# Second norm in another order with early shared expert products, and modulation blocks as TensorE's weights

### Which function is being tuned?

```python
mod = (silu(c) @ wmod).reshape(4, 6, 1, 2048)        # wmod: 2048 x 12288
sa, ca, ga, sb, cb, gb = (mod[:, i] for i in range(6))
ga = (2 * (ga >= 0) - 1) * maximum(abs(ga), 0.25)    # gb the same
h = layernorm(x) * (1 + ca) + sa
x = x + ga * attention(h)     # rope, random features sin/cos, per-token mix over heads, @ Wo.T + bo
h = layernorm(x) * (1 + cb) + sb
scores = sigmoid(h @ gate_w.T)                       # two of eight experts for each token
routed = sum over the two of score-scaled (silu(r @ w1[e].T) * (r @ w3[e].T)) @ w2[e].T
shared = silu(h @ sw1.T) * (h @ sw3.T) @ sw2.T
x = x + gb * (routed + shared)
```

### What does the change do?

Modulation: a block's 128x128 pieces become the weights and the vector `scol` the moving column, so a block gives four columns of 128 instead of a row of 512. Rows 2 to 5 of the modulation are worked on as 128x16 columns once for each row instead of for each block, turned by one transpose and stored. Block 6 of the projection weights (queries) gets a place of its own and is loaded after modulation block 17; block 7 is loaded after modulation block 21 was used, ahead of blocks 22 and 23. Second norm: the tiles come in the order 2, 3, 0, 1, 4 to 7, and a tile's work is spread over more steps (statistics at p, scaling and shift at p + 1, transposes at p + 2, gate at p + 3). The first six products of the shared expert go into steps 96 to 98; its weights get five places, and the first three of w13p are loaded earlier.

```diff
-NORM_STEP = {78: 0, 80: 1, 82: 2, 84: 3, 86: 4, 89: 5, 92: 6, 96: 7}
-LAST = 99
+NORM_SEQ = [2, 3, 0, 1, 4, 5, 6, 7]
+NORM_STEP = {77: 0, 79: 1, 81: 2, 83: 3, 85: 4, 88: 5, 92: 6, 96: 7}
+LAST = 100
...
-def wo_done(t):
-
-    return 12 + t + 1 if t < 4 else 16 + 4 * (t - 4) + 4
+def wo_done(m):
+
+    return 13 + m if m < 4 else 16 + 4 * (m - 4) + 4
...
+def xbuf(t):
+
+    return t if t < 4 else NORM_SEQ[t - 4]
...
+S1_UNITS = [(0, 0), (1, 0), (2, 0), (0, 1), (1, 1), (2, 1)] + [(hc, h) for hc in range(3, 8) for h in range(2)]
+S1_EARLY = {96: [0, 1], 97: [2, 3], 98: [4, 5]}
...
         slot_q = {i: rsb[:, j * 8192:(j + 1) * 8192] for i, j in ((2, 0), (3, 1), (5, 3))}
+        slot_q[6] = r3b[:, 8192:16384]
...
-        sw = [big(163840 + 8192 * i, 8192, BF16) for i in range(3)]
+        sw = [big(o, 8192, BF16) for o in (163840, 172032, 180224, 147456, 155648)]
...
-                  (slot_s[0], ld_s[0], 12), (slot_s[1], ld_s[1], 14)]
+                  (slot_q[6], ld_q[6], 1), (slot_s[0], ld_s[0], 12)]
...
             load_blk(g, 4)
-            for i in (16, 17, 18):
+            for i in (16, 17):
                 load_mod(g, i)
+            load_blk(g, 6)
+            load_mod(g, 18)
             g.wait_ge(u_mm, 32)
             load_blk(g, 5)
             for i in (19, 20, 21):
                 load_mod(g, i)
             g.wait_ge(mod_mm, 21)
-            load_blk(g, 6)
+            load_blk(g, 7)
             for i in (22, 23):
                 load_mod(g, i)
             g.wait_ge(mod_mm, 24)
-            load_blk(g, 7)
-            g.wait_ge(u_mm, 56)
             load_wo(g, 0)
+            g.wait_ge(u_mm, 48)
...
+                if p == 92:
+                    g.wait_ge(xn_a, 20)
+                    g.wait_ge(x1_st[2], 32)
+                    load_shared(g, 0)
+                if p == 95:
+                    g.wait_ge(xn_a, 24)
+                    g.wait_ge(x1_st[3], 32)
+                    load_shared(g, 1)
                 if p == 96:
                     g.wait_ge(wo_mm, 32)
-                    for hc in range(3):
+                    for hc in range(2, 5):
                         load_shared(g, hc)
-                if p in NORM_STEP:
-                    pool_h2(g, NORM_STEP[p])
+                if p - 1 in NORM_STEP:
+                    pool_h2(g, NORM_STEP[p - 1])
...
-            load_shared(g, 3)
-            for i in range(4):
-                g.wait_ge(x1_st[i], 32)
+            load_first(g, 0)
+            load_first(g, 1)
             g.wait_ge(y1_v, 32)
...
             load_shared(g, 7)
-            load_first(g, 0)
+            load_first(g, 2)
...
-        def pe_mod_col(t, i):
...
-            for kc in range(NIC):
-                ins = t.matmul(P[i % 2], scol[:, kc:kc + 1].broadcast_to([128, 128]),
-                               slot_s[half][:, kc * 512:(kc + 1) * 512],
-                               start=(kc == 0), stop=(kc == NIC - 1))
-            ins.then_inc(mod_mm, 1)
+        def pe_mod(t, i):
             half, nth = mod_at(i)
             t.wait_ge(ld_s[half], 16 * nth)
...
+            dst = mod_bank(i)
+            for c in range(4):
+                for kc in range(NIC):
+                    o = kc * 512 + c * 128
+                    ins = t.matmul(dst[:, c:c + 1], slot_s[half][:, o:o + 128], scol[:, kc:kc + 1],
+                                   start=(kc == 0), stop=(kc == NIC - 1))
             ins.then_inc(mod_mm, 1)
-        def pe_mod_row(t, i):
...
-                ins = t.matmul(P[7][0:1, :], scol[:, kc:kc + 1],
-                               slot_s[half][:, kc * 512:(kc + 1) * 512],
...
+        def pe_mod_turn(t, g):
+            t.wait_ge(row_v, row_ops(g + 1) - 1)
+            t.transpose(P[7][0:16, 128:256], mcol, identf[:]).then_inc(row_tr, 1)
...
         def tensor_experts(t):
-            t.wait_ge(t2_ev, 16)
-            t.wait_ge(wo_v, 32)
             pe_rank(t)
             eoff = []
-            for k in range(32):
+            for k in range(6, 32):
                 pe_shared1(t, k)
...
             for p in range(LAST):
...
-                    pe_mod_row(t, MOD_STEP[p])
-                if p - 1 in NORM_STEP:
-                    pe_ln2(t, NORM_STEP[p - 1])
+                    i = MOD_STEP[p]
+                    pe_mod(t, i)
+                if p - 1 in MOD_STEP and MOD_STEP[p - 1] % 4 == 3:
+                    pe_mod_turn(t, (MOD_STEP[p - 1] - 8) // 4)
+                if p - 3 in NORM_STEP:
+                    pe_gate(t, NORM_STEP[p - 3])
+                for k in S1_EARLY.get(p, []):
+                    pe_shared1(t, k)
                 if p - 2 in NORM_STEP:
-                    pe_gate(t, NORM_STEP[p - 2])
+                    pe_ln2(t, NORM_STEP[p - 2])
             tensor_experts(t)
...
         def scalar_prog(s):
...
+                if p - 1 in NORM_STEP:
+                    act_ln2(s, NORM_STEP[p - 1])
                 if p in NORM_STEP:
-                    n = NORM_STEP[p]
-                    act_ln2(s, n)
-                if p - 1 in NORM_STEP:
-                    act_t2(s, NORM_STEP[p - 1])
+                    m = NORM_STEP[p]
+                    act_sqrt(s, m, 8 * NORM_SEQ[m], 64 + 8 * m + 6)
...
+                if p - 2 in NORM_STEP:
+                    act_t2(s, NORM_STEP[p - 2])
...
         def vector_prog(v):
...
+                if p - 1 in NORM_STEP:
+                    m = NORM_STEP[p - 1]
+                    dve_rstd(v, 8 * NORM_SEQ[m], 64 + 8 * m, 8 + m + 1)
                 if STEPS <= p < STEPS + 32:
                     dve_wo(v, p - STEPS)
+                if p - 1 in NORM_STEP:
+                    dve_scale2(v, NORM_STEP[p - 1])
                 if p in NORM_STEP:
                     dve_ln2(v, NORM_STEP[p])
```

More of the change, by code:

```diff
@@ L161, in wo_tile, with row_ops @@
 def wo_tile(w):
+    if w < 12:
+        return w % 4, w // 4
     if w < 16:
-        return w % 4, w // 4
+        return NORM_SEQ[w - 12], 3
     return 4 + (w - 16) // 4, (w - 16) % 4
-def wo_done(t):
-    return 12 + t + 1 if t < 4 else 16 + 4 * (t - 4) + 4
[L173 to L183, removed]
+def wo_done(m):
+    return 13 + m if m < 4 else 16 + 4 * (m - 4) + 4
+def xbuf(t):
+    return t if t < 4 else NORM_SEQ[t - 4]
+def row_ops(g):
+    return sum((5, 2, 2, 5)[:g])
+RING = [188416, 192512, 159744, 49152, 53248, 57344, 61440, 0, 4096, 8192, 12288,
         163840, 167936, 172032, 176128, 180224, 184320, 16384, 20480]
@@ L202, in first_items, with s1_done @@
     return sorted(items)
+def s1_done(hc):
+    return 2 * S1_UNITS.index((hc, 1)) + 2
 def blocks_of(q):
@@ L346, in _build @@
         tabs_ld = sem("tabs_ld")
-        sw_ld = [sem("sw_ld%d" % i) for i in range(3)]
+        sw_ld = [sem("sw_ld%d" % i) for i in range(5)]
         s1_mm = sem("s1_mm")
@@ L534, in sync_prog @@
             s.dma_start(sb, dmod[3:4, :].broadcast_to([128, D])).then_inc(cbs_ld, 16)
[L535 to L545, removed]
+            for m, t in enumerate(NORM_SEQ):
+                x = xbuf(t)
+                s.wait_ge(x_add, wo_done(m))
+                s.dma_start(x1d[t * 128:(t + 1) * 128, :], x1s[x]).then_inc(x1_st[x], 16)
+                if m < 4:
+                    s.wait_ge(xn_a, 4 * (m + 1))
+                    s.wait_ge(x1_st[x], 16)
+                    s.dma_start(x1s[x], dram["xown"][(m + 4) * 128:(m + 5) * 128, :]
+                                ).then_inc(x1_ld[x], 16)
+                put_h2(s, m)
             sync_experts(s)
@@ L913, in pe_wo @@
             tile, ob = wo_tile(w)
-            if w < 16 and tile == 0:
-                t.wait_ge(ld_wo[ob], 16 * (13, 15, 1, 1)[ob])
+            if w in (0, 4, 8, 12):
+                t.wait_ge(ld_wo[ob], 16 * (14, 13, 1, 1)[ob])
             if w == 0:
@@ L974, in pe_shared1 @@
             n, which = divmod(k, 2)
[L975 to L978, removed]
+            hc, half = S1_UNITS[n]
+            slot, nth = sw_at(hc)
+            if which == 0 and half == 0:
+                t.wait_ge(sw_ld[slot], 16 * nth)
+            if half == 1:
+                t.wait_ge(t2_ev, 16)
+            if n < 2:
+                t.wait_ge(t2_ev, 8)
+                t.wait_ge(o_ev, 32)
+                t.wait_ge(wo_v, 31 + n)
+            else:
                 t.wait_ge(s1_h, n - 1)
-            bank = P[3 * which + n % 2]
+            bank = P[6 * which + n % 2]
             for ic in range(NIC):
                 o = which * 2048 + ic * 128
-                ins = t.matmul(bank, sw[hc % 3][:, o:o + 128],
+                ins = t.matmul(bank, sw[slot][:, o:o + 128],
                                h2T[:, ic * 1024 + half * 512:ic * 1024 + half * 512 + 512],
@@ L1299, in scalar_experts @@
         def scalar_experts(s):
[L1300 to L1305 removed]
+            s.wait_ge(h2_p, 32)
+            for k in range(6, 32):
                 if k % 2 == 0:
[L1307 to L1310 removed]
+                    act_shared1(s, k // 2)
                 if k >= FIRST_GATHER:
@@ L1328, in scalar_experts, with dve_stats @@
```

(44 more changed lines are left out.)

225 lines of the change are left out of this document (117 added, 108 removed).

### What did one profiled run look like?

How to read it: one execution, slowest core, us unless ns; L and a number is a source line. 1 busy time by engine, 2 the same in 40 slices (tenths; PEclk the granted TensorE clock), 3 DMA queues, 4 the chain that set the end, 5 groups by cost and what they waited for, 6 DMA issues and landing times.

```text
span 2033.2 us, 25857 instructions; the slowest of 8 cores (1992.0 to 2033.2 us)
## 1 busy us (share of the span) xinstructions
PE 1412.6 (69%) x7837; PEld 732.5 (36%) x7837; DVE 558.5 (27%) x1053; ACT 420.2 (21%) x741; POOL 331.4 (16%) x417
## 2 busy tenths in 40 slices
PE   0646988897766874647995988889894445638483
PEld 0422322332232332323553666666663122213131
DVE  1622666521444534332120111111110001203144
ACT  0421334320133222220220221122221111101110
POOL 1000000000000234334121111011111142303230
PEclk9867888998877987777996999999997677868696
DMA  9799866499924433142769889999979958796865
GB/s 193 169 159 170 152 115 114 84 156 168 130 47 110 99 114 120 77 115 57 154 153 184 145 152 162 161 153 152 164 136 183 207 123 193 194 178 201 206 188 171
DMA packets 78584, 300.43 MB, mean 148 GB/s; under 512 B 20696, under 2 KB 21080, under 8 KB 64512
## 3 DMA queue, kind: packets, MB, share of 16 engines
q0 software_dynamic: 42272, 218.35, 59.0%
q1 hardware_dynamic: 36192, 80.45, 13.7%
HBM read 443.91 MB, written 51.66 MB: 244 GB/s over the span
## 4 chain that ended last, share of the span: by engine, by line
PE 39%; DMA 31%; DVE 11%; issue 9%; another core or an unknown queue 4%; ACT 3%; POOL 2%; SPq 1%; DVEq 0%; ACTq 0%; POOLq 0%
DMA BIG<-w13p 12%; PE pb L1026 10%; PE pb L882 7%; PE pb L983 6%; PE pb L930 5%; DMA BIG<-x1d 5%; DMA BIG<-w2p 4%; DMA BIG<-wmod 3%; PE pb L824 3%; DMA out<-BIG 2%; DMA ebc<-ebias 2%; DVE SM L1418 2%; DMA dmod<-SM 1%; DVE bst L1334 1%
## 5 line engine op out<-in xcount | busy, mean ns | idle before, releaser
L1026 PE MATMUL pb<-BIG 128*128 x2944 | 398.7, 276 | 57.6 <-DMA BIG<-w13p 55.7
L1026 PEld LDWEIGHTS pb<-BIG 128*128 128x128 bf16 x2944 | 286.1, 97 | 157.9 <-issue 80.5
L882 PE MATMUL pb<-BIG 128*128 128x512 bf16 x1024 | 256.6, 406 | 17.1 <-DMA BIG<-wqt 12.8
L1063 PE MATMUL pb<-BIG 128*128 x644 | 173.2, 407 | 133.5 <-DMA BIG<-w2p 114.1
L1543 DVE SCALAR_TENSOR_TENSOR SM<-pb,SM 128x128 bf16<-128x128 f32 x184 | 56.5, 347 | 411.9 <-ACT SM L1285 365.2
L882 PEld LDWEIGHTS pb<-BIG 128*128 128x128 bf16 x1024 | 100.5, 103 | 152.0 <-issue 59.9
L1063 PEld LDWEIGHTS pb<-BIG 128*128 128x128 bf16 x644 | 66.6, 103 | 226.5 <-issue 162.1
L748 POOL DMA_INDIRECT yd<-BIG,SM x92 | 92.8, 1009 | 322.7 <-ACT BIG L1328 299.1
L930 PE MATMUL pb<-BIG 128*128 128x512 bf16 x512 | 130.7, 409 | 8.1 <-DMA SM<-bo 8.1
L1328 ACT COPY BIG<-pb 128x512 f32<-128x512 f32 x92 | 52.7, 587 | 374.8 <-PE pb L1063 247.8
L1556 DVE TENSOR_TENSOR BIG<-pb,BIG 128x512 f32<-128x512 f32 x32 | 22.1, 692 | 385.0 <-PE pb L1079 175.3
(11 more groups left out here) (160 smaller groups left out, 1376.9 us busy)
## 6 DMA issues: line engine op xcount, KB each, us to landing
BIG<-w13p POOLq DMA_DIRECT2D x128, 512.0 KB, 20.9
BIG<-wmod POOLq DMA_DIRECT2D x24, 2048.0 KB, 19.3
BIG<-w2p POOLq DMA_DIRECT2D x32, 1024.0 KB, 32.4
BIG<-yd SPq DMA_DIRECT2D x64, 256.0 KB
BIG<-xin SPq DMA_DIRECT2D x8, 1024.0 KB, 34.4
BIG<-wqt POOLq DMA_DIRECT2D x4, 2048.0 KB, 21.8
BIG<-wot POOLq DMA_DIRECT2D x4, 2048.0 KB, 19.2
BIG<-xown SPq DMA_DIRECT2D x8, 1024.0 KB, 5.0
```

Of the source, the lines that this page charges most:

```text
L882: ins = t.matmul(P[p % 2], lhs, rhs, start=(ic == 0), stop=(not is_v and ic == NIC - 1))
L1026: ins = t.matmul(P[q % 6][:, 256 * h:256 * h + 256], xgT(j)[:, ic * 128:(ic + 1) * 128], BIG[:, RING[r]:RING[r] + 4096][:, bass.ds(expert_ ...
L1063: ins = t.matmul(P[m % 5].rearrange("p (h x) -> p h x", h=2), hTr[hc][:, j * 128:(j + 1) * 128], wv[:, :, bass.ds(expert_at(t, i, eoff, j, ...
```

### How long did it take before?

| | us |
|---|---|
| median of 3 runs (lowest, highest) | 2036.13 (2025.36, 2038.64) |
| the profiled execution's own time | 2034.83 |
| its span on the slowest core, core 5 | 2033.2 |
| spans of the eight cores | 1992.0 to 2033.2 |
| TensorE matmuls busy | 1412.6 (69%) |
| TensorE weight loads busy (overlap the matmuls) | 732.5 |
| VectorE, ScalarE, GpSimd busy | 558.5, 420.2, 331.4 |

### What happened to the run time?

The kernel now needs 2.9% less time.

The changed kernel takes 1978.45 us (median of 4 runs) beside 2037.39 us for the kernel before: the ratio is 0.971, with a 95% interval from 0.964 to 0.978, so 59 us less. The profiled execution has spans from 1941.7 to 1974.0 us on the eight cores (1992.0 to 2033.2 before).

What follows compares the result with a forecast made beforehand. TensorE was taken to set the pace up to the routed experts, with short transfer waits and a small-step chain in the second norm. Terms 20 + 5 + 12 + 40 + 18 + 5 = 100 us, 90 taken: 1946 us, range 1905 to 1990.

Steps and rivals of the forecast that it cites:

- The last column block before the first projection: Before the first projection: the last modulation block's product, now in one-column form, gets shorter; 5 us gained.
- Modulation blocks between the projections: Between projections: 16 blocks as weight load and one-column pairs, about 2.3 us each, 29 us less; 20 us counted for transfers.
- query blocks loaded earlier: Projections: the 12.8 us wait for wqt goes because the last two query blocks are loaded earlier; 12 us gained.
- the wait for modulation blocks stays as it was: Projections: TensorE's wait for modulation blocks, 11.1 us, was to stay unchanged.
- Second norm: Norm's transposes: one more output tile before them takes about half of each wait, 8 times 5, 40 us gained.
- First six shared products: Shared expert's first products move into the norm's remaining wait: 18 us of 23, since gathers may be late for the transposes.
- Two more slabs of w13p early: Start of the routed experts: two more weight slabs there early take about 5 of the 18.2 us wait for w13p.
- The rival to the other side: Pairs cost 98 ns, adding 53 us over 24 blocks; norm gains nothing; about 2064 us; slower by over 1% given 0.03.

### Why the prediction had the direction right and the gain half again too large

The prediction was 1946 us, with 1905 to 1990 as its range; 1978 us were measured. The kernel before took 2037 us, so 90 us were expected and 59 came. The gain has three sources that runs showed: the second norm's work spread over more steps (21 us), the shorter modulation products together with earlier query blocks (22 us), and a shorter way to the first projection (16 us). The main cause of the missing gain is the fourth thing in the change, the early shared products: they were forecast to bring 18 us and cost some 6. Stage lengths below are differences of medians over the eight cores, from one execution of each kernel.

**The last column block before the first projection, forecast as 5 us: 16 us.** The prediction counted only the last block's own product, and that part was right: 6.1 us before and 1.9 after on core 4. It did not see that the last block also arrives 13 us earlier. TensorE's timeline on core 4, kernel before and changed kernel:

```profile
168.38 6.12 PE L814 MATMUL pb<-BIG,scol 128*128 128x512 bf16 x16 [19.96 <-DMA BIG<-wmod]
```

```profile
155.55 1.85 PE L850 MATMUL pb<-scol,BIG 128*128 128x1 bf16 x64 [23.11 <-DMA BIG<-wmod]
```

Each load of a modulation block waits for the product two blocks back. In the kernel before those products took 4.1 to 4.9 us each between the first norm's transposes, and the DMA engines were busy only 0.74 of the time from 50 to 107 us; with one-column products of 1.8 us they are at 0.93, and the whole stage, which ends with the last block's arrival, ends earlier. With the products of blocks 0 to 7 computed three times, and nothing else changed, the first projection came at 185 us instead of 160; part of that are pauses which the long products brought with them (last section). This term was the prediction's one large error on the low side.

**Modulation blocks between the projections, 20 us, and query blocks loaded earlier, 12 us: 22 us together instead of 32.** The price of a block was near: its 64 pairs of a weight load and a one-column product took 1.8 us (28.8 us for 16 blocks), where 2.3 had been worked out from the gate's pairs, and on core 4 66.5 us of product time became 28.8. The Trainium skill gives a floor of about 25 ns between the starts of small matmuls ("TensorE: Matmul & The Clock Gate", section "Back-to-back issue gap"); the trace's 28 ns a pair, weight load included, lies just above it, so the two agree. Of the 29 us that it had worked out for the blocks the prediction counted 20, because of the transfers; the 12 us for the query blocks it counted in full. The other kernels with this stage unchanged read 2 to 6 us less than the changed one, so the gain is 22 to 28 us. What took the rest back:

- The transfers. With the query blocks put back in their old places the stage took 457 us, beside 453 in the changed kernel and 447 to 451 in others that keep the new places: 4 to 10 us, not 12, and nothing that the whole kernel's time shows (ratio 0.971 either way). TensorE's waits show it: 12.4 us for wqt and 7.2 for modulation blocks with the old places, none and 16.7 with the new ones. The wait for wqt went, as forecast; that the wait for modulation blocks stays as it was did not hold.
- The values' way through DRAM, which the prediction did not have. The last value product ends at about 462 us in the changed kernel on core 4; the eight loads that bring the values back in another order are issued from 483 to 524 us, and TensorE, which now comes to the first score-value product at 517 us instead of 560, waits 16.7 us. The sync queue of the changed kernel, core 4:

```profile
438.04 24.99 SPq L530 DMA_DIRECT2D vscr<-BIG  x7
483.14 40.48 SPq L540 DMA_DIRECT2D BIG<-vscr  x8
```

  In the kernel before these loads were issued from 511.7 to 536.4 us, before TensorE needed them; no wait. Computing blocks 8 to 23 twice added 14 us to the stage for some 26 us of work, and on core 4 no wait for the values was left.
- TensorE's clock. The same 1024 projection matmuls took 249.2 us before and 267.7 after on core 4, with a granted clock of 0.90 and 0.85; on the other cores 8 to 17 us more than before. TensorE's timeline of the changed kernel and then of the one before, core 4:

```profile
480.46 1.85 PE L850 MATMUL pb<-scol,BIG 128*128 128x1 bf16 x64 [7.32 <-DMA BIG<-wmod]
482.17 5.93 PE L912 MATMUL pb<-BIG 128*128 128x512 bf16 x16
...
488.33 3.63 PE L912 MATMUL pb<-BIG 128*128 128x512 bf16 x16
```

```profile
457.39 4.99 PE L824 MATMUL pb<-BIG,scol 128*1 128x512 bf16 x16 [2.51 <-DMA BIG<-wmod]
462.31 3.63 PE L882 MATMUL pb<-BIG 128*128 128x512 bf16 x16
```

  Behind a wait, the slow stretch (5.9 or 5.0 us for 16 matmuls instead of 3.6) was taken by the block's own 512-column products before; now the one-column block leaves it to the projection behind it. From 107 to 150 us, with nothing but one-column blocks and waits, the granted clock is 0.50, the lower of the two levels (1.2 of 2.4 GHz), where it was 0.74 before. The Trainium skill describes in "TensorE: Matmul & The Clock Gate", section "HAM oscillation — how this bites in real kernels", how matmuls behind a wait for a transfer start at the lower clock; this trace agrees, with the 5.9 us. No run here takes the clock's part by itself, so the 18.5 us are read from the traces and not isolated.

**Second norm, 40 us: 21 us.** With the early products taken out, the stage from the first output product to the rank product took 244 us, and with the norm's work put back in one step as well it took 265 us, as before. So the spread over steps is what shortens it, and the mechanism was right. The size was off: the prediction took 5 us off each of eight waits. With no early product the waits sum to 57.7 us on core 4 (83.7 before), 26 us less and not 40: the last wait stays at 14.8 us (15.3 before), because the last tile has no further output tile behind it that could cover it, and the others fall by 3.6 us each ((83.7 - 15.3 - 57.7 + 14.8) / 7), a little less than the 4 us of an output tile. Those 3.6 us are the mis-sized part of this term.

**First six shared products, 18 us: a loss of 6 us.** This is the step that failed, and it is the largest part of the miss, 24 us between forecast and outcome. The prediction let them "move into the remaining wait" and named the gathers only as a discount. That wait was 14.8 us and some 23 us of products were put into it (7.1 and 15.8 us on core 4), with a wait of 7.3 us for the second weight tile in their midst, whose load was issued behind GpSimd's last addition; and they stand in TensorE's program ahead of the last norm's transposes, which head the chain routing, scatter, table, gather. The last tile was ready at 852 us and transposed from 867 us on. The gathers came that much later, and since six products fewer stood in front of them, TensorE waited 13.0 us for the first gathered tile. With no shared product early, the way from the first output product to the first routed one took 391 us instead of 397; with only the first two early, which fit the wait, 384. The 391 us are the middle of two groups: 384 to 386 us on cores 0 to 3, and 397 to 402 us on cores 4 to 7, which stood still 7 to 12 us inside the shared products without a cause that the profile shows. Between cores without such pauses (394 to 396 us with the six early, 384 to 386 us with none) the early products cost about 10 us; on cores with pauses they cost next to nothing, since the wait for the gathers takes the pauses up. With two products early the whole kernel took 1966.6 us, ratio 0.967 (0.964 to 0.970) to the kernel before; the times' intervals overlap with the changed kernel's 0.971 (0.964 to 0.978), so the 13 us rest on the stages of the traces, in which each of the eight cores took less than 391 us with two early, and all but one more than 392 with six.

**Two more slabs of w13p early, 5 us: nothing.** Core 4 waited 20.6 us for w13p in the first 48 us of the routed experts, and 21.4 us before (17 to 22 and 17 to 23 us over the eight cores). The loads behind those slabs still wait for the last gathered tile; no run tested this term alone.

**The rival to the other side** had each pair cost 98 ns, the length of a weight load in the trace. They cost 28 ns: a pair's pace is read from the busy time of a group divided by its count; the mean length of one instruction is another thing (164 ns for these products), since loads and products overlap.

Added up over the stages: 16 + 22 + 21 - 6 = 53 us, beside the 52 us by which the median spans differ (2013 and 1961); the slowest core gained 59.

### What carries over to other kernels?

Work moved into an engine's idle time must fit that idle time, and must stand behind, not ahead of, the instructions that head the next long chain: here two products in the gap were worth more than six on every core, and none more than six on the cores without pauses. When one engine's product releases the next load of a stage that ends with transfers, its length counts more than its share of busy time; when it is made shorter elsewhere, ask first which transfer will be late next, here a round trip through DRAM that nothing had waited for.

### What did the hardware show that had not been expected?

- A block of 64 pairs of a 128x128 weight load and a one-column product took 1.8 us, 28 ns a pair, and almost the same whether the granted clock around it was 0.50 (107 to 150 us) or 0.87 (160 to 210 us): 1.85 us and 1.75 us a block.
- Tripled, such a block had pauses, and the trace shows what for. After about 130 pairs TensorE sat idle for 4.27 us with no releaser in the profile. The timeline of the kernel with blocks 0 to 7 tripled, core 4, and the DMA queues of the same core from 139.0 to 143.3 us, within the pause:

```profile
135.20 3.80 PE L850 MATMUL pb<-scol,BIG 128*128 128x1 bf16 x132 [12.14 <-DMA BIG<-wmod]
143.26 1.76 PE L850 MATMUL pb<-scol,BIG 128*128 128x1 bf16 x60 [4.27 <-issue]
```

```profile
q0 software_dynamic: 45, 0.74, 98.1%
q8 instruction: 1, 0.02, 1.8%
```

  The one packet of the queue named instruction, 16 KB, landed at 142.1 us. There are 41 such pauses of over 0.7 us on the eight cores up to 200 us, and every one ended 1.2 to 1.6 us after a 16 KB packet of that queue had landed. So TensorE had run out of its own program there, beside DMA engines that the weight loads kept 0.90 busy; no run varies this by itself. The pauses add up to 11 to 16 us a core, so that run's 25 us measure more than tripled product time.
- The shared products (16 matmuls of 512 columns each) had other pauses: up to 3 us in front of single matmuls, 7 to 12 us in all on cores 4 to 7 and at most 0.3 us on cores 0 to 3 in the kernel without early products; in the changed kernel it was cores 0, 1 and 3 that had 3.6 to 5.7 us of them. On core 7 none of its pauses has an instruction packet in it (such packets landed at 868 and 912 us, the pauses lie between 882 and 896). Their cause stays open.
